# Attention score products with 54 contracted rows per half of the array, two heads of a pair side by side

## The diff under test

A head's stack is cut from rows that it shares with its neighbour to 54 rows of its own: high part, low part, six bias rows, high part. The first head of a pair lies on partitions 0 to 53, the second on 64 to 117, queries and keys alike. Matmuls of the two halves are issued one after the other into two banks. The first products come in pairs (s1_pair) that take two of the three banks together, the second products likewise (s2_pair), and the plan places pairs in half-slots in place of single products in quarter-slots. A pass over the key blocks covers pairs 0 to 7 with both heads and then 8 to 15, where it was one head of all 16 pairs; the rows of the output weights are put in the matching order. The copies of queries, keys and bias rows into the stacks become twice as many, one for each half. The turning of the shift comes four pieces into the next tile, not three.

```diff
@@ -52,16 +52,17 @@
 PAIRS = H1 // 2
 SCALE = float(D1) ** -0.5
 BIAS_ROWS = 6
-PD = 2 * D1
-LOW, HIGH2, BIAS_AT = 32, 64, 96
-STK = BIAS_AT + D1
+LOW, BIAS_AT, HIGH2 = D1, 2 * D1, 2 * D1 + BIAS_ROWS
+STK = HIGH2 + D1
+HROW = 64
+V_AT, V_FIRST = STK, HROW - STK
 SPAN = S // 2
 CHUNKS = HID // P
-CHUNK_ROWS = PAIRS * SPAN * D1 // P
+BIAS_PART = PAIRS * BIAS_ROWS
 QKV = HID + P
 VW = 32
 S1_BUFS, S2_BUFS, P_BUFS = 3, 3, 12
-LEAD, DELAY = 3, 3
+LEAD, DELAY = 3, 4
 EARLY_THIRD = 12
 
 NE, RANK, SCALING = 28, 8, 2.0
...
@@ -185,19 +182,22 @@
 
 
     start = [t * (t + 1) for t in range(NT)]
-    left = row_maxima_order()[len(sum(early_maxima_order(), [])):]
-    due = [left.index((t, len(score_pieces(t)))) + 1 if t >= 2 else 0 for t in range(NT)]
+    units = []
+    for t, n in row_maxima_order()[len(sum(early_maxima_order(), [])):]:
+        if n == len(score_pieces(t)) or n % 2 == 0:
+            units.append([(t, n)])
+        else:
+            units[-1].append((t, n))
+    due = [units.index([(t, len(score_pieces(t)))]) + 1 if t >= 2 else 0 for t in range(NT)]
     done, credit = 0, 0.0
-    for n in range(4 * (start[NT - 1] - LEAD)):
-        even = max((due[t] - done) / (4 * (start[t] - LEAD) - n) for t in range(2, NT) if 4 * (start[t] - LEAD) > n)
+    for n in range(2 * (start[NT - 1] - LEAD)):
+        even = max((due[t] - done) / (2 * (start[t] - LEAD) - n) for t in range(2, NT) if 2 * (start[t] - LEAD) > n)
         credit += even
-        take = min(int(credit + 1e-6), len(left))
+        take = min(int(credit + 1e-6), len(units) - done)
         credit -= take
-        slots[n // 4][3][n % 4] = left[:take]
-        left = left[take:]
+        slots[n // 2][3][1 + 2 * (n % 2)] = sum(units[done:done + take], [])
         done += take
-    for last in left:
-        slots[start[NT - 1] - LEAD][3][0].append(last)
+    slots[start[NT - 1] - LEAD][3][1] += sum(units[done:], [])
 
 
     enter, busy, at = [], set(), 0
...
@@ -337,12 +337,12 @@
         wkv_hi = at("wkv_hi", c_at, 90, [P, KC, QKV], F32R)
         wkv_lo = at("wkv_lo", c_at, 100, [P, KC, QKV], F32R)
         qt = at("qt", c_at, 0, [P, PAIRS, S], F32R)
-        kt = at("kt", c_at, 74, [STK, 2, S], F32R)
+        kt = at("kt", c_at, 74, [HROW + STK, S], F32R)
         kv = at("kv", c_at, 64, [P, SPAN])
         qh = at("qh", c_at, 82, [P, CHUNKS, SPAN], F32R)
         ql = at("ql", c_at, 118, [P, CHUNKS, SPAN], F32R)
-        rows = at("rows", c_at, 110, [P, 2 * CHUNK_ROWS], F32R)
-        k_rows = nt_hi[0:2 * D1].rearrange("r h k n -> r h (k n)")
...
@@ -530,49 +530,62 @@
                     sp.dma_start(wkv_raw[:], A["wkv"]).then_inc(wkv_in, 16)
                 if c == 5:
                     sp.dma_start(f32(rows[:]), A["c_rows"]).then_inc(tab_in, 16)
-                    sp.dma_start(nx[0:2 * D1, 0], A["c_krows"]).then_inc(tab_in, 16)
+                    sp.dma_start(nx[0:BIAS_ROWS, 0], A["c_krows"]).then_inc(tab_in, 16)
             sp.wait_ge(down_done, 2 * NJ)
             sp.wait_ge(rows_ready, 2)
             sp.dma_start(wo1_raw[:], A["wo1"]).then_inc(wo1_in, 16)
 
             def bias_rows_in(h):
                 if h:
-                    sp.wait_ge(qrow_in, 16 * h)
-                sp.dma_start(f32(qt[BIAS_AT:BIAS_AT + D1, :, span(h)]),
-                             f32(rows[:, h * CHUNK_ROWS:(h + 1) * CHUNK_ROWS])).then_inc(qrow_in, 16)
+                    sp.wait_ge(qrow_in, 32 * h)
+                for p in range(2):
+                    at_row = HROW * p + BIAS_AT
+                    sp.dma_start(f32(qt[at_row:at_row + BIAS_ROWS, :, span(h)]), f32(rows[:, 2 * h + p])).then_inc(qrow_in, 16)
 
             def key_rows_in(h):
 
-                sp.wait_ge(k_hi_ready, h + 1)
+                sp.wait_ge(k_ready, h + 1)
                 if h:
-                    sp.wait_ge(kt_in, 16 * h)
-                sp.dma_start(f32(kt[BIAS_AT:BIAS_AT + D1, :, span(h)]), f32(k_rows[:, h, :])).then_inc(kt_in, 16)
+                    sp.wait_ge(kt_in, 32 * h)
+                for p in range(2):
+                    at_row = HROW * p + BIAS_AT
+                    sp.dma_start(f32(kt[at_row:at_row + BIAS_ROWS, span(h)]), f32(k_rows[:, h, :]))\
+                      .then_inc(kt_in, 16)
 
             def queries_in(n):
 
-                f, rest = n % CHUNKS, (pairs(n), span(n // CHUNKS))
+                f = n % CHUNKS
+
+                def copy(at_row, p, staged):
+                    r = slice(HROW * p + at_row, HROW * p + at_row + D1)
+                    sp.dma_start(f32(qt[r, pairs(n), span(n // CHUNKS)]), f32(staged[HROW * p:HROW * (p + 1)]))\
+                      .then_inc(q_in[f], 16)
+
                 if n >= CHUNKS:
-                    sp.wait_ge(q_in[f], 48)
+                    sp.wait_ge(q_in[f], 96)
                 sp.wait_ge(q_hi_ready, n + 1)
-                sp.dma_start(f32(qt[(slice(0, PD), *rest)]), f32(q_high_of(n))).then_inc(q_in[f], 16)
-                sp.dma_start(f32(qt[(slice(HIGH2, HIGH2 + PD), *rest)]), f32(q_high_of(n))).then_inc(q_in[f], 16)
+                for at_row in (0, HIGH2):
+                    for p in range(2):
+                        copy(at_row, p, q_high_of(n))
                 sp.wait_ge(q_low_ready, n + 1)
-                sp.dma_start(f32(qt[(slice(LOW, LOW + PD), *rest)]), f32(q_low_of(n))).then_inc(q_in[f], 16)
+                for p in range(2):
+                    copy(LOW, p, q_low_of(n))
 
             def shift_rows_in(t):
 
                 sp.wait_ge(shift_t_ready, t + 1)
                 for p in range(2):
                     for part in range(2):
-                        row = BIAS_AT + BIAS_ROWS * p + BIAS_ROWS - 2 + part
+                        row = HROW * p + BIAS_AT + BIAS_ROWS - 2 + part
                         src = (2 * p + part) * PAIRS
                         sp.dma_start(f32(qt[row:row + 1, :, cols(t)]), f32(shift_t[src:src + PAIRS, t % 2, :]))\
                           .then_inc(shift_in[t % 2], 16)
 
             bias_rows_in(0)
-            key_rows_in(0)
             for n in range(CHUNKS):
                 queries_in(n)
+                if n == 1:
+                    key_rows_in(0)
             bias_rows_in(1)
             key_rows_in(1)
             shift_rows_in(0)
...
@@ -776,10 +789,10 @@
             def k_low(h):
 
                 dve.wait_ge(k_hi_ready, h + 1)
-                r = slice(HIGH2, HIGH2 + PD)
                 for p in range(2):
-                    ins = dve.scalar_tensor_tensor(kt[r, p, span(h)], KVP[h][r, :], kpick[r, p:p + 1],
-                                                   f32(kt[r, p, span(h)]), ALU.mult, ALU.subtract)
+                    r = slice(HROW * p + BIAS_AT, HROW * p + STK)
+                    ins = dve.scalar_tensor_tensor(kt[r, span(h)], KVP[h][r, :], kpick[r, :], f32(kt[r, span(h)]),
+                                                   ALU.mult, ALU.subtract)
                 ins.then_inc(k_ready, 1)
 
             def row_maxima(t, n):
@@ -857,7 +870,8 @@
                     o = BG.rearrange("p (i g v) -> p i g v", i=4, g=4)
                     r = rsum[:, t % 2, q, :].rearrange("p (i g) -> p i g", i=4)
                     link(dve.reciprocal(r, o[:, :, :, D1]))
-                    to = attn.rearrange("p (g i q d) -> p i g q d", g=4, i=4, q=2)[:, :, :, q, :]
+                    w = HID // 2
+                    to = attn[:, q * w:(q + 1) * w].rearrange("p (i g d) -> p i g d", i=4, g=4)
                     dve.tensor_tensor(to, o[:, :, :, 0:D1], r.unsqueeze(3).broadcast_to([P, 4, 4, D1]), ALU.mult)\
                        .then_inc(bg_o_read, 1)
                 elif step == "low":
...
@@ -1071,15 +1085,15 @@
                 if h:
                     act.wait_ge(v_turned, h)
                 act.activation(kv[:], KVP[h], ACT.Copy).then_inc(kv_copied, 1)
-                for p in range(2):
-                    r = slice(0, STK)
-                    ins = act.activation(kt[r, p, span(h)], KVP[h][r, :], ACT.Copy, scale=kpick[r, p:p + 1])
-                ins.then_inc(k_hi_ready, 1)
+                r = slice(0, HROW + STK)
+                act.activation(kt[:, span(h)], KVP[h][r, :], ACT.Copy, scale=kpick[r, :]).then_inc(k_hi_ready, 1)
 
             def values_in(h):
                 act.wait_ge(v_turned, h + 1)
-                act.activation(vals[:, HALF * h:HALF * (h + 1), 0:D1],
-                               VT.rearrange("p (t n) -> p t n", t=HALF)[:, :, BIAS_AT:BIAS_AT + D1], ACT.Copy)\
+                v = VT.rearrange("p (t n) -> p t n", t=HALF)
+                dst = vals[:, HALF * h:HALF * (h + 1), :]
+                act.activation(dst[:, :, 0:V_FIRST], v[:, :, V_AT:HROW], ACT.Copy)
+                act.activation(dst[:, :, V_FIRST:D1], v[:, :, HROW + V_AT:HROW + V_AT + D1 - V_FIRST], ACT.Copy)\
                    .then_inc(v_ready, 1)
 
             for t in range(HALF, NT):
...
@@ -1466,32 +1480,48 @@
             down(2 * NJ - 1)
 
 
-            def s1_item(t, n):
+            def turn_shifts(t):
```

(135 more changed lines are left out.)

## The computation

```python
qkv = hidden_states @ Wqkv
q = qkv[..., :nH * d].reshape(B, S, nH, d)
k = qkv[..., nH * d:nH * d + d]
v = qkv[..., nH * d + d:]
scores = jnp.einsum('bqhd,bkd->bhqk', q, k) * scale
...
alibi = slopes[:, None, None] * (pos_k - pos_q).astype(jnp.float32)
causal = pos_k <= pos_q
scores = jnp.where(causal[None, None], scores + alibi[None], NEG_INF)
probs = jax.nn.softmax(scores, axis=-1)
attn = jnp.einsum('bhqk,bkd->bqhd', probs, v).reshape(B, S, H)
return attn @ Wo
```

## The kernel as it stood

| | before |
|---|---|
| median time | 778.66 us (776.94 to 785.12, 3 runs) |
| profiled execution: time / span | 778.07 us / 776.2 us |
| PE busy | 743.3 us (96%) |
| DVE busy | 454.8 us (59%) |
| ACT busy | 360.7 us (46%) |
| POOL busy | 264.2 us (34%) |
| chain that ended last: first products L1488 / second products L1574 / value products L1586 | 8% / 8% / 7% of the span |

### Profiler output for the unedited kernel

How to read it: one execution, slowest core, us unless ns; L and a number is a source line. 1 busy time by engine, 2 the same in 40 slices (tenths; PEclk the granted TensorE clock), 3 DMA queues, 4 the chain that set the end, 5 groups by cost and what they waited for, 6 DMA issues and landing times.

```text
span 776.2 us, 9718 instructions
## 1 busy us (share of the span) xinstructions
PE 743.3 (96%) x3570; PEld 515.6 (66%) x3570; DVE 454.8 (59%) x1017; ACT 360.7 (46%) x606; POOL 264.2 (34%) x215
## 2 busy tenths in 40 slices
PE   6999997999999999999998899999999999999996
PEld 4568886888888788788776445655545454343884
DVE  5778775421112326411766988787887887234685
ACT  3545555433333533332420455555565666787122
POOL 2755556663367664342502101012000203021233
PEclk9999999999999999999998999999999999999999
DMA  8911001342223223210790680001000000000011
GB/s 330 368 55 69 1 1 41 114 178 96 108 82 100 100 85 102 102 42 0 122 147 12 86 122 3 1 2 53 3 1 1 2 1 1 15 0 1 1 55 54
DMA packets 15988, 51.55 MB, mean 66 GB/s; under 512 B 2435, under 2 KB 3331, under 8 KB 14534
## 3 DMA queue, kind: packets, MB, share of 16 engines
q1 hardware_dynamic: 15942, 50.95, 23.3%
HBM read 41.11 MB, written 2.10 MB: 56 GB/s over the span
## 4 chain that ended last, share of the span: by engine, by line
PE 71%; DVE 8%; DMA 2%; ACT 1%; POOL 1%; issue 1%; SPq 0%; POOLq 0%; DVEq 0%
PE psum L1574 8%; PE psum L1488 8%; PE psum L1586 7%; PE psum L1328 7%; PE psum L1359 7%; PE psum L1361 7%; PE psum L1360 7%; PE psum L1330 6%; PE psum L1329 6%; PE psum L1333 3%; DVE rowmax L800 3%; DVE psum L796 2%; PE psum L1577 2%; DMA qt<-shift_t 2%; PE psum L1497 1%; PE psum L1499 1%
## 5 line engine op out<-in xcount | busy, mean ns | idle before, releaser
L1149 ACT ACTIVATE probs<-psum 128x512 f32<-128x512 f32 x288 | 161.0, 603 | 92.8 <-PE psum L1574 60.1
L1168 POOL TENSOR_TENSOR rstd<-ve,mhalf 128x1 f32<-128x1 f32 x64 | 36.9, 577 | 331.0 <-DVE ve L622 322.3
L1488 PE MATMUL psum<-kt,qt 112*128 112x512 f32 (+3 forms) x384 | 131.0, 398 | 4.6 <-DVE rowmax L800 3.3
L800 DVE TENSOR_REDUCE rowmax<-psum 128x1 f32<-128x512 f32 (+2 forms) x176 | 113.2, 685 | 20.2 <-PE psum L1488 11.0
L1203 POOL TENSOR_TENSOR wf_lo<-wf_raw,wf_hi 128x1536 fp32r<-128x1536 f32 x28 | 98.1, 3503 | 74.4 <-ACT wf_hi L942 74.3
L1574 PE MATMUL psum<-qt,kt 112*128 112x512 f32 x288 | 120.5, 440 | 1.8 <-DMA qt<-shift_t 1.3
L1574 PEld LDWEIGHTS psum<-qt,kt 112*128 112x128 f32 x288 | 53.5, 190 | 61.9 <-ACT probs L1149 49.9
L694 DVE TENSOR_TENSOR hid<-silu,psum 128x512 f32<-128x512 f32 x28 | 19.2, 687 | 127.4 <-PE psum L1361 116.4
L1488 PEld LDWEIGHTS psum<-kt,qt 112*128 112x128 f32 x384 | 70.3, 194 | 30.7 <-DVE rowmax L796 9.9
L796 DVE CUSTOM_DVE_ANT_0 psum<-psum,late 128x512 f32<-128x512 f32 (+1 forms) x128 | 77.6, 647 | 19.5 <-PE psum L1488 18.5
L1359 PE MATMUL psum<-mt_hi,wf_hi 128*128 128x512 f32 x224 | 87.7, 391 | 0.3 <-PE psum L1330 0.3
(11 more groups left out here) (158 smaller groups left out, 1305.1 us busy)
## 6 DMA issues: line engine op xcount, KB each, us to landing
wf_raw<-in_wf SPq DMA_DIRECT2D x28, 768.0 KB, 4.3
wo_raw<-in_wo SPq DMA_DIRECT2D x9, 1024.0 KB, 11.3
x<-in_x SPq DMA_DIRECT2D x8, 256.0 KB, 9.6
wq_raw<-in_wq SPq DMA_DIRECT2D x8, 256.0 KB, 4.7
qt<-qh SPq DMA_DIRECT2D x8, 256.0 KB, 10.6
qt<-mt_hi SPq DMA_DIRECT2D x8, 256.0 KB, 11.9
out<-x SPq DMA_DIRECT2D x8, 256.0 KB, 2.0
we_raw<-in_we SPq DMA_DIRECT2D x4, 382.0 KB, 7.7
```

The lines of the kernel that those rows point to most:

```text
L800: dve.tensor_reduce(rowmax[:, b, part, q, j:j + nh], s1_bank(use)[:, 0:nh * kw].rearrange("p (h k) -> p h k", h=nh), X, ALU.max)\
L1149: act.activation(probs[:, use % P_BUFS, :], s2_bank(use), ACT.Exp).then_inc(p_ready, 1)
L1488: ins = pe.matmul(dst[:, i * kw:(i + 1) * kw], qt[0:STK, j + i, cols(t)], kt[:, q, k0:k0 + kw], start=(i == 0), stop=not diagonal, skip_gr ...
```

## Expected

TensorE was taken to bound the attention, and VectorE after the change. 778.7 - 20 (430-660 us) - 4 (660-705 us) + 1 (copies, up to 3) = 755 us, 8 times in 10 between 737 and 776 us.

## Timing with the edit

Change in run time: +7.4%.

The changed kernel takes 840.09 us (833.52 to 846.52, 4 runs) against 778.66 us: slower, by a ratio of 1.074 (95% interval 1.065 to 1.084). Ratios here leave out executions that are clearly longer than the others of their kernel, so one can differ a little from the quotient of two medians.

The account below looks back on a forecast made before the run.

Parts of the forecast that it names:

- TensorE limits the attention: From 430 to 660 us in the attention, TensorE was taken as the limit, busy in 226.5 of 230 us.
- A pair in 450 to 550 ns in place of 820, 70 to 90 us less for TensorE: 430-660 us: two score products side by side take 450-550 ns, not about 820, taking 70-90 us from TensorE.
- More array shapes in turn: 430-660 us: one of the reasons why VectorE was not expected to get full; no size of its own.
- VectorE becomes the limit and fills to 90%: 430-660 us: VectorE, 82% busy before, becomes the limit; at 90% the stretch takes 210 us, 20 us less.
- Copies: up to 3 us: Ahead of the 430-660 us stretch: query copies double in number at the same bytes, costing up to 3 us.
- The other side, 795 us by waits for two banks: 430-660 us: halves don't overlap and two-bank claims add 0.2 us per pair, ending about 795 us; slower by over 1%: 0.13.

## Review

### Why the prediction was wrong

755 us was forecast, 840 came. The loss of 61 us has two main causes, and each is enough for most of it. The order of the work in pairs alone, on the old stacks with whole-array products and at a clock of 0.96 to 0.98, took 824.6 us, 46 us more than the kernel before. The products of 54 rows alone, issued one at a time in the old order, took 849.7 us; with all 118 rows in their place, which makes them whole-array products, 790.2 us. Side by side, the half-array products were to pay for the order. At full clock they do so in part: a stretch of 48 exponentials takes 60.4 us, 64.1 with the order alone and 55.8 before. But they bring half clock and a later start, and the changed kernel ends 15 us behind the order alone.

- **TensorE limits the attention.** Right for the kernel before, which kept it in work for 226.5 of 230 us.
- **A pair in 450 to 550 ns in place of 820, 70 to 90 us less for TensorE.** This step failed first: it priced the old products too high. The 412 and 436 ns of the busy rows are from start to end; in the timeline products of the same shape start 0.23 us apart, so that two cost 0.46 us already. Nor do the two kinds of score product take 114.4 + 92.2 = 206.6 us of the stretch: they stand in turn and overlap each other, and together they cover 157.9 us. The Trainium skill (TensorE: Matmul & The Clock Gate, Back-to-back issue gap) gives the distance of two starts of products by themselves at full clock as the columns over 2.4 GHz and 2.5 ns, 216 ns for 512 columns. The trace, at 0.23 us, is near this; the 131 ns that the Trainium skill gives in the same section for a stream of weight loads and products it does not show. Beside a change of shape a pair costs 0.33 us, a gain of 0.13 us for each of at most 261 pairs in the stretch (half of 311 and 212 products): 34 us, and not 70 to 90. In a row of pairs a pair costs about as much as one whole-array product, but even that would give only 261 x 0.23 = 60 us.
- **More array shapes in turn.** Named, but without a price. A product behind one of another shape starts about 0.1 us later than behind one of its own (0.33 against 0.23 us), and so does the product after it: two pairs between two projections took 1.33 us where six whole-array starts would take 1.38. The Trainium skill (TensorEngine Tiling (Array Packing), Tiling Modes, Key Properties) states that a change of tiling mode drains the engine; the trace is in line with it, by these 0.1 us.
- **The clock stays.** Not said, but assumed in every term, because the rows had 0.98 to 1.00. With 64 contracted rows in the otherwise unchanged kernel before, the clock was 0.88 and the time 894.4 us; with 65 rows 0.96 and 790.8 us. The changed kernel's own executions lengthen by 0.31 us for each us at half clock, which puts the clock, as an estimate, at 32 us of its loss (some 104 us more at half clock than before). By the same estimate 9 of the 46 us of the order alone are clock, too.
- **VectorE becomes the limit and fills to 90%.** It fell instead from 82% (189.2 of 230 us) to 70% (161.4). With the order in pairs alone, at a clock of 0.89 to 1.00 in these stretches, it was 73% (168.0). Before first products, waiting for row maxima in the main, TensorE stood idle for 36.9 us in the changed kernel and for 23.9 with the order alone, where it had stood 1.1 us. The reading, argued from these waits: with only three banks, a pair must find two free, and a consumer has at most three pieces in hand while TensorE does projections and values; it then runs dry, and TensorE in turn stands before a bank that is still read. Letting each product of a pair wait for its own bank gave 17 us back (823.2 us), some of it by less half clock. Whether the rest lies in the half-slots or in the later turn of the shift was not tried.
- **Copies: up to 3 us.** 12 us: with the new layout, whole-array products and the old order the time was 790.2 against 778.2 us. The first score started 7.8 us later and the first exponential 10.7 us, and behind it nothing was lost (282.3 us from the first to the last, 282.5 before).
- **The other side, 795 us by waits for two banks.** It forecast 16 us of loss, a third of the 46 us that the order in pairs costs alone. It was tied to halves that don't overlap; they overlapped, and the waits came all the same.

The single losses don't add up: 46 (order), 59.5 (half-array products one at a time) and 12 (rest of the layout) make 117.5 us, and 61 were measured. Each of the first two holds half clock of its own. With the 54-row products in pairs the kernel is 7 to 10 us faster than with them one at a time (840 against 847 to 850 us), so side by side does return something; how much of that is TensorE's time and how much clock was not parted. How the 61 us divide between the two causes stays open, since taking either of them away leaves the other.

### What to carry to other kernels

Price a matmul by the distance of two starts, not by its mean duration in a table of busy time: the ends overlap, and a saving counted from them (70 to 90 us) was more than twice what there was (34 us). Two half-array products side by side pay in a row of such pairs, where four pairs took as long as four whole-array products (0.49 and 0.48 us); between products of another shape two pairs saved 0.05 us. A stretch that stays in that shape was not tried. The clock has to be watched as a cost of its own. Work that claims two of three buffers at a time can give away the overlap that the buffers are for, so test such an order alone, on the old data, first: here it cost 46 us.

### What was not expected of the hardware

- One contracted row decides: 65 rows 790.8 us, 64 rows 894.4 us, with the same number of instructions in the same order.
- The granted clock went to half, and stayed there, while TensorE had work nearly without a gap: with 64 rows it was busy 168.1 of 170 us from 430 to 600 us, at 0.50 all along, and with 54-row products one at a time it fell at 594 us after 10 us without idle time. Long half clock goes with half-array products here, not with idle time alone; short half clock comes with whole-array products too (the longest piece is 195 us with 64 rows and 27 us with 65).
- With the same 64-row products the clock later stood at 1.00 (660 to 705 us), so the shape does not hold it down for good; what brought it back was not found.
- How long the clock stays down differs between executions of the same kernel: 832.5 to 846.5 us for the changed one, at mean clocks of 0.939 down to 0.915.
